# Attention maxima of two query blocks in eight by a + max(b - a, 0), with the difference made on TensorE

## The diff under test

In the first use, from unit 2 on, query blocks 4 and 7 of each unit are done in another way. For these blocks the ring gets only the two banks of the first key half (a, one for each head), not the two of the second (b). GpSimd negates the queries of the two blocks ahead of time (`minus_q`). TensorE makes b - a for both heads in a score tile, with four matmuls, as an extra entry ("side") in the sequence of score tiles, after the value products of a step. ScalarE takes the relu of that tile into SBUF (`gain`), and VectorE does one two-input operation for each head, a + gain with its maximum along the row, in place of two reduces. The semaphore `exp_done` becomes `score_read` and counts relus too. The step that uses a side tile is the one after the step that makes it: sides are made in steps 0 and 3 and used in steps 1 and 4. The second use is not changed in this.

```diff
+    SIDES = (4, 7) if NQ == 2 else ()
...
+        minus_q, gain = sb("minus_q", [P, 2, len(SIDES), P], BF16) if SIDES else None, sb("gain", [P, 2, G])
+        larger = sb("larger", [P, G], BF16)
...
-            return [("first",) + divmod(f, FIRSTS) for f in range(start, start + PER_STEP) if f < units * FIRSTS]
+            made = [("first",) + divmod(f, FIRSTS) for f in range(start, start + PER_STEP) if f < units * FIRSTS]
+            return [x for x in made if not (folded(x[1], x[2] // 4) and x[2] // 2 % 2)]
+
+        def folded(u, p):
+
+            return u >= 2 and p in SIDES
+
+        def sides(u, k):
+
+            v, j = divmod((u + 1) * FIRSTS + (k + 1 + LEAD) * PER_STEP, FIRSTS)
+            return [("side", v, j // 4)] if v < units and folded(v, j // 4) else []
...
+        slots = [x for u in range(units) for k in range(KT) for x in [("exp", n) for n in tiles(u, k)] + sides(u, k)]
+        slot = {x: m for m, x in enumerate(slots)}
...
+            def negate(u):
+
+                pool.wait_ge(loaded[u % NB], (u // NB + 1) * 6 * 16)
+                if u >= 4:
+
+                    pool.wait_ge(score_made, slot["side", u - 2, SIDES[-1]] + 1)
+                of_q = qs[u % NB][:, 0].rearrange("r (p q) -> r p q", q=P)[:, SIDES[0]:SIDES[-1] + 1:SIDES[-1] - SIDES[0]]
+                nc.gpsimd.tensor_scalar(minus_q[:, u % 2], of_q, -1.0, None, ALU.mult).then_inc(minus_ready, 1)
...
+            def gains(x):
+                _, u, p = x
+                m = slot[x]
+                act.wait_ge(score_made, m + 1)
+                last = [y for y in slots[:m] if y[0] == "side"][-1:]
+                for y in last:
+
+                    wait_read(act, ("first", y[1], 4 * y[2] + 1))
+                nc.scalar.activation(gain[:, :, :], score[m % 2][:, :, :], ACT.Relu).then_inc(score_read, 1)
...
                     if k == 0 and u:
                         take_result(u - 1)
+                    for x in sides(u, k):
+                        gains(x)
...
             def reduce_first(x):
-                _, _, j = x
+                _, u, j = x
                 dve.wait_ge(ring_made, place[x] + 1)
+                if folded(u, j // 4):
+                    if j % 2 == 0:
+                        dve.wait_ge(score_read, slot["side", u, j // 4] + 1)
+                    if (u, j) == (2, 4 * SIDES[0]):
+                        dve.wait_ge(mx_ready, 2)
+                        nc.vector.memset(pm[:, :, SIDES[0]:SIDES[-1] + 1:SIDES[-1] - SIDES[0], 1], LOWEST).then_inc(pm_set, 1)
+                    else:
+
+                        dve.wait_ge(ring_read, nth[x])
+                    nc.vector.tensor_tensor_reduce(larger[:, :], bank(x)[:, :], gain[:, j % 2], 1.0, LOWEST, ALU.add, ALU.max,
+                                                   pm[:, j % 2, j // 4, 0:1]).then_inc(ring_read, 1)
+                    return
...
-                if n >= 2:
-
-                    pe.wait_ge(exp_done, n - 1)
+                if m >= 2:
+
+                    pe.wait_ge(score_read, m - 1)
...
+            def second_half_less_first(x):
+
+                _, u, p = x
+                m = slot[x]
+                pe.wait_ge(score_read, m - 1)
+                pe.wait_ge(minus_ready, u - 1)
+                for n, (q, keys) in enumerate(((qs[u % NB][:, 0, p * P:(p + 1) * P], slice(G, 2 * G)),
+                                               (minus_q[:, u % 2, SIDES.index(p)], slice(0, G)))):
+                    for h in range(2):
+                        rows = slice(ROWS[h], ROWS[h] + 4 * DH)
+                        mm = nc.tensor.matmul(score[m % 2][:, h], q[rows], ks[u % NB][rows, 0, keys], start=n == 0, stop=n == 1)
+                mm.then_inc(score_made, 1)
...
                     elif u:
                         products(u - 1, KT - 1)
+                    for x in sides(u, k):
+                        second_half_less_first(x)
```

More of the change, by code:

```diff
@@ L30 @@
 LN_EPS = 1e-5
+LOWEST = -3.0e38
 LN_LINKS = 3 * K4 + 1
@@ L1001, in ffn_attend @@
         mx_ready, parts_ready, neg_ready, identb_ready = sem("mx_ready"), sem("parts_ready"), sem("neg_ready"), sem("identb_ready")
-        score_made, exp_done, pv_done = sem("score_made"), sem("exp_done"), sem("pv_done")
+        score_made, score_read, pv_done = sem("score_made"), sem("score_read"), sem("pv_done")
+        minus_ready, pm_set = sem("minus_ready"), sem("pm_set")
         osb_ready, out_chain, heads_out = sem("osb_ready"), sem("out_chain"), sem("heads_out")
@@ L1028, in firsts, with tiles @@
             start = (u + 1) * FIRSTS + (k + LEAD) * PER_STEP
-            return [("first",) + divmod(f, FIRSTS) for f in range(start, start + PER_STEP) if f < units * FIRSTS]
+            made = [("first",) + divmod(f, FIRSTS) for f in range(start, start + PER_STEP) if f < units * FIRSTS]
[5 more added lines that the diff above has]
+            return [("side", v, j // 4)] if v < units and folded(v, j // 4) else []
+        def tiles(u, k):
+            return range((u * KT + k) * NQ, (u * KT + k + 1) * NQ)
         before = [("first", 0, j) for j in range(FIRSTS)] + [("maxima", 0)] + [("first", 1, j) for j in range(LEAD * PER_STEP)]
@@ L1040, in ffn_attend, with last_slot @@
         nth = {x: n for n, x in enumerate(x for x in order if x[0] != "maxima")}
+        slots = [x for u in range(units) for k in range(KT) for x in [("exp", n) for n in tiles(u, k)] + sides(u, k)]
+        slot = {x: m for m, x in enumerate(slots)}
+        def last_slot(u, k):
+            return slot["exp", tiles(u, k)[-1]]
         def bank(x):
@@ L1050, in wait_read @@
                 eng.wait_ge(ring_read, nth[x] + 1)
-        def tiles(u, k):
-            return range((u * KT + k) * NQ, (u * KT + k + 1) * NQ)
         @block.sync
@@ L1062, in load @@
                 if u >= NB:
-                    sp.wait_ge(score_made, (u - NB + 1) * KT * NQ)
+                    sp.wait_ge(score_made, last_slot(u - NB, KT - 1) + 1)
                 q, k, at = qs[u % NB], ks[u % NB], u % NB
@@ L1157, in load_rest @@
                 if u >= NB:
-                    pool.wait_ge(score_made, (u - NB + 1) * KT * NQ)
+                    pool.wait_ge(score_made, last_slot(u - NB, KT - 1) + 1)
                 q, k, at = qs[u % NB], ks[u % NB], u % NB
@@ L1187, in split_piece @@
                     load_piece(n + 2)
+            def negate(u):
[4 more added lines that the diff above has]
+                nc.gpsimd.tensor_scalar(minus_q[:, u % 2], of_q, -1.0, None, ALU.mult).then_inc(minus_ready, 1)
             for u in range(units):
+                if SIDES and u + 2 < units:
+                    negate(u + 2)
                 if u and u + NB - 1 < units:
@@ L1203, in exps @@
                 for n in tiles(u, k):
-                    act.wait_ge(score_made, n + 1)
+                    m = slot["exp", n]
+                    act.wait_ge(score_made, m + 1)
                     if n >= 4:
                         act.wait_ge(pv_done, (n - 4) // NQ + 1)
-                    nc.scalar.activation(probs[n % 4][:, :, :], score[n % 2][:, :, :], ACT.Exp,
-                                         scale=SCALE).then_inc(exp_done, 1)
+                    nc.scalar.activation(probs[n % 4][:, :, :], score[m % 2][:, :, :], ACT.Exp,
+                                         scale=SCALE).then_inc(score_read, 1)
+            def gains(x):
+                _, u, p = x
+                m = slot[x]
+                act.wait_ge(score_made, m + 1)
+                last = [y for y in slots[:m] if y[0] == "side"][-1:]
+                for y in last:
+                    wait_read(act, ("first", y[1], 4 * y[2] + 1))
+                nc.scalar.activation(gain[:, :, :], score[m % 2][:, :, :], ACT.Relu).then_inc(score_read, 1)
             def negatives(u):
@@ L1252, in largest @@
             def largest(u):
-                wait_read(dve, ("first", u, FIRSTS - 1))
+                wait_read(dve, [x for x in order if x[0:2] == ("first", u)][-1])
+                if u == 2 and SIDES:
+                    dve.wait_ge(pm_set, 1)
                 if u:
@@ L1330, in second_pass @@
             def second_pass(u, k, n):
-                queries = slice(n % NQ * G, (n % NQ + 1) * G)
+                queries, m = slice(n % NQ * G, (n % NQ + 1) * G), slot["exp", n]
                 if k == 0 and n % NQ == 0:
@@ L1342, in second_pass @@
                         rows = slice(ROWS[h], ROWS[h] + count)
-                        mm = nc.tensor.matmul(score[n % 2][:, h], ks[u % NB][rows, part, k * P:(k + 1) * P],
+                        mm = nc.tensor.matmul(score[m % 2][:, h], ks[u % NB][rows, part, k * P:(k + 1) * P],
                                               qs[u % NB][rows, part, queries], start=part == 0, stop=part == 1)
                 mm.then_inc(score_made, 1)
+            def second_half_less_first(x):
[9 more added lines that the diff above has]
+                mm.then_inc(score_made, 1)
             def products(u, k):
```

(2 more changed lines are left out.)

## What the kernel has to compute

```python
attn = jnp.einsum('bhqd,bhkd->bhqk', q, k) / np.sqrt(DH).astype(np.float32)
attn = jax.nn.softmax(attn, axis=-1)
sa = jnp.einsum('bhqk,bhkd->bhqd', attn, v)
```

## Where the time went without the edit

| | |
|---|---|
| time, median of 3 | 2315.35 us (2312.06 to 2316.86) |
| profiled execution, own time | 2313.44 us |
| its span, slowest core | 2311.7 us (all cores 2297.0 to 2311.7) |
| mean granted TensorE clock, per core | 0.908 to 0.915 |
| busy over the span | PE 84%, DVE 66%, ACT 44%, POOL 35% |
| reduces of the first pass (L1249), both uses | 1152, 718.3 us |
| exponentials (L1208), both uses | 576, 561.9 us |

### Profiler output for the unedited kernel

One profiled execution on the slowest core, in us unless ns is written; L12 is line 12 of the kernel. 1 busy time (PEld: TensorE's weight loads), 2 busy tenths in 40 slices (PEclk: granted clock), 3 DMA queues, 4 the chain that ended last, 5 costly groups with the idle time before them and its releaser, 6 DMA issues. The chain is left out here.

```text
span 2311.7 us, 33920 instructions; the slowest of 8 cores (2297.0 to 2311.7 us)
## 1 busy us (share of the span) xinstructions
PE 1953.2 (84%) x12162; PEld 1216.6 (53%) x12162; DVE 1532.1 (66%) x3214; ACT 1019.0 (44%) x1526; POOL 817.1 (35%) x952
## 2 busy tenths in 40 slices
PE   5899838999999999996738999999759998537868
PEld 5788712333233233223627888898657777412256
DVE  5897638999999999991753544454347776436533
ACT  3454524778777777774522212222132221106720
POOL 3356864233222122100451424243354441255310
PEclk9999956999999999997868999999879999658979
DMA  4024552222211111104431100100040000233110
GB/s 123 1 65 123 171 138 86 61 69 74 70 42 56 53 42 56 34 2 120 154 127 46 38 26 28 35 24 26 15 140 21 18 18 12 87 115 99 51 45 9
DMA packets 116731, 145.62 MB, mean 63 GB/s; under 512 B 22516, under 2 KB 91380, under 8 KB 115926
## 3 DMA queue, kind: packets, MB, share of 16 engines
q1 hardware_dynamic: 92982, 106.66, 15.0%
q0 software_dynamic: 23584, 36.80, 5.5%
HBM read 94.02 MB, written 49.03 MB: 62 GB/s over the span
## 5 line engine op out<-in xcount | busy, mean ns | idle before, releaser
L1249 DVE TENSOR_REDUCE f_fa_pm<-f_fa_ring 128x1 f32<-128x512 f32 x1152 | 718.3, 684 | 83.7 <-PE f_fa_ring L1318 79.0
L1208 ACT ACTIVATE f_fa_probs<-f_fa_score 128x1024 f32<-128x1024 f32 x576 | 561.9, 1022 | 215.9 <-PE f_fa_score L1343 213.1
L1318 PE MATMUL f_fa_ring<-f_fa_ks,f_fa_qs 64*128 64x512 bf16 x1152 | 304.6, 401 | 66.1 <-DMA f_fa_qs<-ffn_qk 55.5
L1343 PE MATMUL f_fa_score<-f_fa_qs,f_fa_ks 64*128 64x512 bf16 (+1 forms) x2304 | 319.0, 383 | 28.9 <-issue 15.1
L1357 PE MATMUL f_fa_acc<-f_fa_probs,f_fa_va 128*32 128x512 f32 (+1 forms) x2560 | 316.8, 567 | 2.2 <-ACT f_fa_probs L1208 1.1
L1318 PEld LDWEIGHTS f_fa_ring<-f_fa_ks,f_fa_qs 64*128 64x128 bf16 x1152 | 85.1, 94 | 389.4 <-DVE f_fa_pm L1249 260.6
L1343 PEld LDWEIGHTS f_fa_score<-f_fa_qs,f_fa_ks 64*128 64x128 bf16 (+1 forms) x2304 | 112.8, 96 | 141.9 <-issue 39.8
L1896 POOL TENSOR_TENSOR fe_hl<-fe_v,fe_hh 128x384 fp32r<-128x384 f32 x88 | 88.8, 1016 | 102.5 <-ACT fe_hh L1935 102.3
L1977 DVE SCALAR_TENSOR_TENSOR fe_acc<-fe_ex,fe_row,fe_acc 128x256 f32<-128x256 f32 x132 | 63.9, 484 | 87.1 <-PE fe_ex L2052 84.0
L1149 POOL COPY f_fa_va<-f_fa_values 128x256 f32<-128x256 f32 x40 | 15.8, 395 | 298.6 <-PE f_fa_acc L1357 273.7
L2742 POOL TENSOR_TENSOR ra_prod<-ra_q 128x1024 f32<-128x1024 f32 x32 | 72.6, 2270 | 101.9 <-ACT ra_q L2783 101.3
(11 more groups left out here) (450 smaller groups left out, 4441.8 us busy)
## 6 DMA issues: line engine op xcount, KB each, us to landing
ffn_qk<-fr_parts SPq DMA_DIRECT2D x96, 128.0 KB, 2.3
f_fa_ks<-ffn_qk SPq DMA_DIRECT2D x80, 128.0 KB
f_fa_raw<-w POOLq DMA_DIRECT2D x20, 512.0 KB, 6.1
fe_row<-sorted_rows SPq DMA_DIRECT2D x11, 780.0 KB, 4.4
f_fa_qs<-ffn_qk SPq DMA_DIRECT2D x128, 64.0 KB
f_fa_ks<-ffn_qk POOLq DMA_DIRECT2D x160, 32.0 KB, 3.1
f_fa_values<-ffn_values SPq DMA_DIRECT2D x5, 1024.0 KB, 12.2
fr_x<-x SPq DMA_DIRECT2D x8, 512.0 KB, 9.6
```

What stands on the lines that cost most here:

```text
L1208: nc.scalar.activation(probs[n % 4][:, :, :], score[n % 2][:, :, :], ACT.Exp, scale=SCALE).then_inc(exp_done, 1)
L1249: nc.vector.tensor_reduce(pm[:, j % 2, j // 4, j // 2 % 2:j // 2 % 2 + 1], bank(x)[:, :], AX.X, ALU.max).then_inc(ring_read, 1)
L1318: nc.tensor.matmul(bank(x)[:, :], qs[u % NB][rows, 0, p * P:(p + 1) * P], ks[u % NB][rows, 0, half * G:(half + 1) * G], start=True, stop=T ...
L1343: mm = nc.tensor.matmul(score[n % 2][:, h], ks[u % NB][rows, part, k * P:(k + 1) * P], qs[u % NB][rows, part, queries], start=part == 0, s ...
```

## Expected

It took VectorE's four reduces to set a 2.49 us step, then TensorE and ScalarE as the longer chain. Terms +0.9, +0.7, +0.4, -0.7, -1.0 sum to +0.3 us a unit, by 30 units +9 us: 2324 us, range 2290 to 2345.

## Timing with the edit

The kernel now needs 2.0% more time.

| | before | after |
|---|---|---|
| time, median | 2314.64 us | 2361.56 us |
| ratio | | 1.0199, 95% interval 1.0179 to 1.022 |
| profiled execution, own time and span | 2313.44, 2311.7 us | 2365.18, 2363.4 us |
| first to last exponential of the first use | 373.6 to 1061.0, 687.4 us | 370.5 to 1105.8, 735.3 us |
| period of a unit, copy of a result to the next | 21.63 us | 23.04 us |

The change makes the kernel 2% slower, outside the range given. In some executions the cores of one die run at a lower granted clock and take longer; without them the median after is 2357.94 us (one of four, at 2406.97 us, left out), the last experiment has two of its four left, and the other medians move by less than 1 us.

The account below looks back on a forecast made before the run.

Parts of the forecast that it names:

- Slower: Whole kernel: the change makes it slower by over 0.2%, chance 0.56.
- The side matmuls lengthen TensorE's path, +0.9 us a unit: First attention stage, TensorE: two side tiles per unit add 0.45 us each, +0.9.
- TensorE waits for the relu, +0.7 and +0.4 us: Next step's second score tile waits until ScalarE has read the side tile: +0.7 us at one, about +0.4 at the other.
- Two pairs of first-pass banks fall away, -0.7 us: TensorE's path per unit: two pairs of first scores are taken away, -0.7 us with their waits.
- The two-input operation takes 0.75 to 0.8 us: VectorE, four per unit: 687 ns measured plus waiting for the one before; VectorE falls some 1.9 us, off the path.
- With VectorE relieved, the six full steps go from 2.49 toward 2.32 us, -1.0 us a unit: Six full steps: four reduces set 2.49 us; TensorE moves toward its own work of 2.32, -1.0 us a unit.
- The 2.32: TensorE's own work in a step: two pairs about 0.22 us each, scores 0.88, products 1.0, about 2.32 us.
- The other outcome that the prediction named: Relu waits swallowed by slack in neighbouring steps: unit 20.8 us, kernel about 2291; faster by over 0.2% had chance 0.27.
- The 19.8 us a unit: First attention stage: all three engines' own sums stay near 19.8 us a unit, leaving slack for the relu waits.

Follow-up runs that it names:

- the last experiment: Kernel before, with only the first bank's reduce of each first-use step reading 256 of 512 columns; two executions took 2281.16 and 2287.8 us.

## Review

### Why the prediction was wrong in size

The direction was right and the size was not: 2324 us was forecast, with 2345 as the upper bound, and the kernel took 2361.56 (2357.94 us is what the runs below are compared with). "Slower" had a chance of only 0.56.

The attention goes through units of eight steps. In a step TensorE makes four banks of first-pass scores, in a ring of three banks that VectorE reduces, and two score tiles that ScalarE reads. At the end of two steps of each unit the change puts a side tile (b - a, made by TensorE in one of the two score tiles), and in the step after each of them TensorE makes two first-pass banks in place of four; that step is called light here, the others full.

The main cause of the measured outcome is that in the two light steps TensorE can't start its second score tile until ScalarE has read the side tile for the relu. With the relu cut to 8 columns a head and all else of the change kept, the kernel took 2316.64 us against 2357.94, so the full relu and what waits for it cost 41 us; in the traces a unit went from 23.04 to 21.70 us, and TensorE's two waits were 0.68 and 0.63 us of it. The side matmuls cost another 26 us (2316.64 us with them, 2290.51 us without side tiles, relus and negation). What the change takes away gives back only 24 us (2290.51 against 2314.44 us). These are differences along one chain of kernels, so their sum is the whole change whatever the cause; what bears the shares out is the period of a unit, which moved by +1.34, +0.85 and -0.78 us, each in the steps named.

Step by step:

- **The side matmuls lengthen TensorE's path, +0.9 us a unit.** Right. The steps that end with a side tile grew by 0.43 and 0.44 us.
- **TensorE waits for the relu, +0.7 and +0.4 us.** Right in mechanism. The first wait was 0.68 us (the second score tile could start at 701.96 and started at 702.64). The second was nearly as long, 0.63 us and not 0.4: the tile could start at 711.33 and started at 711.96, and the step is 2.82 us long, 2.18 with the short relu. In this step no copy of a result delays the relu, but the side tile is made behind all products of the step before it, so ScalarE sat idle for 0.82 us until the relu could begin at 710.88.
- **Two pairs of first-pass banks fall away, -0.7 us.** Nearly right. A light step without waits took 2.19 us and a full one 2.49, so -0.6.
- **The two-input operation takes 0.75 to 0.8 us.** Close. It took 691 ns, and two in a row start 0.84 us apart. It isn't on the path, as forecast: with the short relu the same operations are there, and a light step takes 2.18 us, as long as without any side tile (2.19).
- **With VectorE relieved, the six full steps go from 2.49 toward 2.32 us, -1.0 us a unit.** This is the step that failed. The six gained 0.19 us together, all of it in one step. Had the sum held -0.2 instead of -1.0, and 0.65 instead of 0.4 for the second wait, it would have come to +1.35 us a unit, about 2356 us. The 2.32 itself was too low: it gave each pair of first-pass banks 0.22 us, and the pair ahead of the products takes 0.31 even when it waits for nobody.

Why the full steps did not shorten is shown by narrowing reduces in the kernel before. Four reduces at 0.62 us make 2.48, and a step lasted 2.49, so VectorE's total looked like the bound. In a plain full step it is a coincidence of two numbers. With three of the four reduces cut to half their columns VectorE's busy time fell from 193.5 to 142.95 us in 200, and a full step still lasted 2.49 us. With only the first cut it fell to 2.41 us, and the kernel to 2281 to 2288 us, below the 2299.01 us of the other. A plain full step is a loop through two engines: TensorE makes bank one at the step's start; VectorE sees it 0.42 us later (711.10 to 711.52 in the run with three cut) and needs 0.68 us to read it; only then can bank four, which reuses its place in the ring of three, be made, and the products begin 0.39 us after the read; they take 1.0 us, and then comes the next step: 0.42 + 0.68 + 0.39 + 1.0 = 2.49. The work on the other reduces is not in this loop. With the loop out of the way a step took 2.41 us, with no wait in the rows of TensorE's matmuls, so in a plain full step even a perfect relief of VectorE had 0.08 us to give and not 0.17.

VectorE's total does count where a step has more for it to do. Cutting three reduces took two steps of a unit, one with an extra reduce and the one behind it, from 2.78 and 2.84 us to 2.59 and 2.49, which is the whole gain of that kernel. The change itself got only the first of the two, the 0.19 us named above.

By this account a longer ring would loosen the loop; no run tried it. The Trainium skill, "PSUM — Partial Sum Buffer", section "PSUM: the matmul accumulator", says that PSUM has 8 banks of 2 KiB for each partition; the program's tiles take all of them (three ring banks, two score tiles of two banks, one accumulator), so neither a fourth ring bank nor a third score tile was there to be had.

The other outcome that the prediction named, a unit of 20.8 us and a kernel of about 2291 us with the waits for the relu swallowed by slack in neighbouring steps, did not come: the step behind each light step is no shorter for the wait (3.07 us with and without the change, and 2.59 with the full and the short relu). Only the kernel without side tiles ran at that speed, a unit in 20.85 us and the whole in 2290.51 us. The 19.8 us a unit that the prediction put for the work of all three engines stands in no row; in the kernel after, VectorE is busy 18.6 us of a unit (161.45 of 200) and ScalarE 17.9 (155.68 of 200).

### What to carry to other kernels

When an engine's work per step equals the step's length, that does not show that it sets the step: follow one buffer from its making through its reading to its reuse, and check whether that loop has the same length. In a step that such a loop sets, work that an engine is relieved of pays only if it was in the loop; here half of one reduce in it gave more than halves of three outside it. A new entry in a rotation of two buffers makes the maker wait, two entries on, until the new entry has been read; price it as making, reading and the reader's other duties in order, for each place where it stands.

### What the runs showed of the hardware

The two-input reduction with a result in bf16 and an accumulated maximum is recorded as two VectorE instructions, the operation and a read of the accumulator, as the groups of the kernel after between 300 and 1100 us show.

```profile
L1305 DVE DVE_READ_ACCUMULATOR2_ANT f_fa_pm<- 128x1 f32 x120 | 9.9, 82 | 0.0
```

The Trainium skill, "VectorE: DVE Perf Modes", section "Two Vector instructions with no wait between them", says that an operation which also writes out its accumulator is two instructions. The trace agrees: 691 ns and then 82 ns. Plain reduces of a bank start 0.62 us apart though each is recorded with 0.68.

The profiled execution after has two units of 25.80 and 24.63 us at the start, where the next are 23.04. Busy time and granted clock of its core there, and of another core of the same execution (the eighth figure from the left, behind POOL's count, is the clock):

```profile
core 3: us, PE busy (x) PEld busy (x) DVE busy (x) ACT busy (x) POOL busy (x), PEclk, DMA share, GB/s
...
397.00:423.00 26.00, 25.34 (x175) 7.16 (x173) 19.29 (x38) 19.25 (x23) 7.84 (x12) 0.81 0.21 52
423.00:448.00 25.00, 24.34 (x175) 6.98 (x173) 18.82 (x37) 19.37 (x22) 8.22 (x13) 0.87 0.19 54
448.00:471.00 23.00, 21.76 (x173) 6.39 (x169) 18.72 (x36) 18.69 (x22) 7.81 (x13) 1.00 0.23 59
```

```profile
core 0: us, PE busy (x) PEld busy (x) DVE busy (x) ACT busy (x) POOL busy (x), PEclk, DMA share, GB/s
...
397.00:423.00 26.00, 24.16 (x191) 7.07 (x191) 20.22 (x41) 21.69 (x26) 9.99 (x17) 1.00 0.20 58
```

On core 3 the granted clock came to its full level, 2.4 GHz, over 40 us later than on core 0, and its two long units, 4.4 us beyond twice 23.04, lie in that stretch. On core 0 the same units were not long: from 397.6 to 558.9 us eight copies of a result follow at 23.04 us each. The kernel before and the one with the short relu had 1.00 from 397 us on in the cores profiled. Whether the gaps that the relu puts into TensorE's work delay the rise is not settled: core 3 was at 0.81 from 377 to 397 us, before its first relu at 397.8. In two other executions the kernel after took 2357 to 2358 us, 7 us less than the profiled one.
